# New slot tables for every stage of an eight-core two-layer block, and a new order of VectorE's work at the start of local attention

## The chip, the cores and the metric

One Trainium2 chip, eight cores, each with its own two of sixteen sequences. The cores exchange nothing. The metric is device microseconds of the slowest core, as a median of runs. Names of engines: PE is TensorE, DVE VectorE, ACT ScalarE, POOL GpSimd, SP SyncE.

## The reference, cut to what matters

Each sequence has 512 tokens of 128 features. Six residual stages follow one another, each on the layer norm of x:

```python
x = x + 0.5 * moe(norm(x))       # 8 experts, softmax gate, threshold 0.1
x = x + latent_attention(norm(x))  # 16 heads, keys and values through a latent of 32, causal
x = x + 0.5 * moe(norm(x))       # the same weights again
x = x + 0.5 * proto(norm(x))     # two nearest of 32 prototypes, rank-16 factors
x = x + local_attention(norm(x))   # 16 heads, windows of 16 rows, heads mixed by w_th
x = x + 0.5 * proto(norm(x))
```

## The kernel before

The program has two parts with a barrier between them: preparation and latent attention, then local attention. In each part one attention is the main work, and the mixture of experts (class `Moe`) and the prototype layer (class `Proto`) of the other sequence run beside it. One sequence is "batch" 0, the other batch 1.

**How the order is set.** Every engine runs the same nest of steps and slots, and at a slot of a step issues those pieces whose number in a table is this slot. The main work is issued so in `Latent` (8 slots a step, 37 steps, one step for one block of 128 queries and four heads) and in `Local` (16 slots a step, 19 steps, one step for a pair of windows of 32 queries). The tables are `PE_SCORE`, `ACT_EXP`, `DVE_MAX` and so on. Each engine works through its own list strictly in order, so an instruction that waits holds up all that stands behind it on that engine.

**The side work.** A `Side` object holds a list of ticks (65 for a mixture, 64 for a prototype layer, 23 for `Weights`, 45 for `Fold`), and `side.tick()` at the end of every slot runs as many of them as the ratio of list to slots asks for. `SIDE` gives the number of slots over which each list is spread, `SWITCH` the step of `Latent` at which the mixture and prototype layer of batch 0 begin. Within a mixture `LOW_AT`, `HIGH_AT`, `LOW_OUT`, `HIGH_OUT`, `PAIR_AT` and `ADD_AT` say at which tick the four token blocks' expert products (PE), their weighted sums (DVE L228 and ACT L305) and the additions of POOL (L335, L340, L347) come. In `Proto` the five tables at L416 do the same for its last part.

**Preparation.** `Prepare` turns weights on PE (L853, L861, L870) and copies them on ACT (L810, L815, L821) at the ticks `PE_AT` and `ACT_AT` while the mixture of batch 0 runs. `keep_warm` (L50) issues products of the identity matrix that nothing reads; `WARM_FIRST` and the `WARM` tables say how many, one before each of several pieces. A product is two records in the trace.

**Latent attention.** In step s PE scores block s in up to four packs of one bank each (L1497 and the mask L1499; blocks with three or four key tiles have four packs), DVE takes the negative maximum of a pack (L1285), ACT the exponentials (L1365) and DVE the reciprocal (L1290), POOL normalises block s - 1 (L1422), PE turns block s - 2 (L1509, in two halves, `PE_TURN_A` and `PE_TURN_B`), ACT and DVE copy it back (L1373, L1297), and PE attends block s - 3 (L1522). The packs share three banks. Turning, attending, projecting and the output projection share three others in the order of the list `jobs`, which the PE slots set; a piece that takes a bank waits until the piece three places ahead has been copied out of it. The three first projections of batch 1 (L1480, L1477) come in steps 12 to 14; their results are copied by ACT (L1353) and DVE (L1277, L1269).

**Local attention.** DVE first clears margins, sums the mixed value-output matrix over the heads (`M_sum`, L1818) and norms x (L119 to L168). PE turns the result, ACT copies it to `xnT` (L182), DVE makes the key windows (L1772), PE projects (L1946, L1950) and the steps begin. In a step PE scores (L1971, L1979), turns (L1992), attends (L2010, L2012) and every second step projects out (L2029); `BACK_BY_DVE` and `Z_BY_DVE` say which copies (L1712, L1723) DVE takes. The lines that wait ahead of the start are

```python
nc.vector.memset(self.xnT[:, :, :], 0.0).then_inc(self.cleared.sem, 1)
...
dve.wait_ge(*m.m1_ready)
nc.vector.tensor_reduce(self.M_sum[:, :], m.M1[:, :, :].rearrange("p h o -> p o h"), AX.X, ALU.add).then_inc(self.summed.sem, 1)
dve.wait_ge(m.proto.done.sem, m.proto.done.at(0))
norm.vector_stats(dve, 0, 0)
norm.vector_apply(dve, 0, 0)
windows(0)
```

## Time and profile before

| what | value |
|---|---|
| median of three runs | 473.73 us (470.76 to 511.23) |
| the profiled execution | 472.42 us |
| its span on the slowest core (core 5) | 470.9 us |
| spans of the eight cores | 463.3 to 470.9 us |
| mean granted PE clock, cores 0 to 3 and 4 to 7 (median) | 0.912 and 0.894 of full speed |
| busy: PE, DVE, ACT, POOL | 382.8, 230.2, 245.6, 161.7 us |

The span runs from the first to the last instruction of a core, the time lies 1.5 us above it. "Busy" counts a matmul from its start to its modelled end. "Idle before" is the time an engine stood still ahead of an instruction, with what ended the wait behind the arrow.

### The profile page before, as it was taken

How to read it: one execution, taken by the hardware profiler on the slowest of the kernel's cores; microseconds unless marked ns; L12 is line 12 of the kernel's file. 1: busy time of each engine (PE TensorE's matmuls, PEld its weight loads, DVE VectorE, ACT ScalarE, POOL GpSimd, SP SyncE). 2: the span in 40 equal slices, each digit the busy share in tenths (PEclk: the TensorE clock that was granted, in tenths of full speed). 3: DMA queues.
4: the chain of work that ended last, by engine and by line, in shares of the span. 5: the costliest groups of instructions: out<-in, count | busy, mean ns of one | idle time of the engine just before them, and what ended most of it. 6: DMA issues, size and time to landing. Idle time of an engine off the chain costs nothing. (4 is left out here: it accounts for less than half of the span.)

```text
span 470.9 us, 11336 instructions; the slowest of 8 cores (463.3 to 470.9 us)
## 1 busy us (share of the span) xinstructions
PE 382.8 (81%) x3659; PEld 284.7 (60%) x3659; DVE 230.2 (49%) x650; ACT 245.6 (52%) x884; POOL 161.7 (34%) x228
## 2 busy tenths in 40 slices
PE   4997558978979997997768078949889999889976
PEld 3883345646847675654556067527567787657935
DVE  2114546673564458765772734555264335443241
ACT  1224437885856786885832034645266557644121
POOL 4204105676544465667550010343031112221010
PEclk8699567999996999999999669979999999878867
DMA  6640002212153344120000000000000000000000
GB/s 155 131 155 8 0 14 76 53 41 59 34 157 113 79 163 119 30 63 3 1 1 0 1 1 2 0 3 2 1 2 3 2 1 3 2 1 1 3 22 22
DMA packets 20520, 18.01 MB, mean 38 GB/s; under 512 B 7536, under 2 KB 15536, under 8 KB 20208
## 3 DMA queue, kind: packets, MB, share of 16 engines
q1 hardware_dynamic: 17584, 13.10, 10.8%
q10 hardware_dynamic: 2880, 4.19, 2.8%
q8 instruction: 31, 0.51, 0.5%
q14 instruction: 25, 0.20, 0.1%
HBM read 7.32 MB, written 2.62 MB: 21 GB/s over the span
## 5 line engine op out<-in xcount | busy, mean ns | idle before, releaser
L1422 POOL TENSOR_TENSOR latent_p<-latent_p,latent_rinv 128x512 f32<-128x512 f32 (+1 forms) x96 | 83.6, 900 | 76.3 <-DVE latent_rinv L1290 76.2
L1365 ACT ACTIVATE latent_p<-bank,latent_nmax 128x128 f32<-128x128 f32 (+3 forms) x128 | 67.3, 538 | 24.8 <-DVE latent_nmax L1285 23.5
L1285 DVE TENSOR_REDUCE latent_nmax<-bank 128x1 f32<-128x384 f32 (+3 forms) x88 | 55.3, 637 | 36.5 <-PE bank L1499 36.4
L1497 PE MATMUL bank<-latent_stack,q_stack 128*128 128x128 f32 (+3 forms) x128 | 50.9, 446 | 8.2 <-DVE lat L1269 5.8
L1509 PE MATMUL bank<-ident,latent_p 128*128 128x128 f32 x320 | 45.6, 282 | 12.0 <-POOL latent_p L1422 5.3
L1881 ACT ACTIVATE local_p<-bank,local_nmax 128x65 f32<-128x65 f32 x128 | 38.8, 326 | 21.5 <-DVE local_nmax L1782 19.8
L1739 POOL TENSOR_TENSOR local_p<-local_p,local_rinv 128x256 f32<-128x256 f32 x32 | 19.8, 617 | 85.4 <-DVE local_rinv L1787 85.4
L1509 PEld LDWEIGHTS bank<-ident,latent_p 128*128 128x128 f32 x320 | 36.0, 145 | 17.3 <-issue 17.2
L1373 ACT COPY latent_pT<-bank 128x512 f32<-128x512 f32 x56 | 32.0, 591 | 18.2 <-PE bank L1509 17.7
L1497 PEld LDWEIGHTS bank<-latent_stack,q_stack 128*128 128x128 f32 x128 | 26.3, 208 | 17.8 <-issue 17.6
L363 PE MATMUL bank<-expert_w,moe_xnT 128*128 128x512 f32 x64 | 34.4, 626 | 1.9 <-DVE x_res L228 1.3
L2029 PE MATMUL bank<-M,local_zT 128*128 128x128 f32 x256 | 31.3, 283 | 0.0
L2029 PEld LDWEIGHTS bank<-M,local_zT 128*128 128x128 f32 x256 | 30.6, 200 | 0.0
L228 DVE SCALAR_TENSOR_TENSOR x_res<-bank,moe_w,x_res 128x128 f32<-128x128 f32 x64 | 22.2, 346 | 15.9 <-PE bank L363 11.4
L1499 PE MATMUL bank<-causal,identb 128*128 128x128 bf16 x128 | 29.7, 240 | 0.0
L1522 PE MATMUL bank<-latent_pT,lat 128*32 128x128 f32 x640 | 25.0, 284 | 5.6 <-ACT latent_pT L1373 3.8
L2012 PE MATMUL bank<-local_pT,xwin 64*128 64x512 f32 (+1 forms) x64 | 21.9, 585 | 7.6 <-ACT local_pT L1712 7.6
L1881 ACT ACTIVATION_READ_ACCUMULATOR local_p<-bank,local_nmax 128x1 f32 x128 | 27.6, 216 | 0.0
L1365 ACT ACTIVATION_READ_ACCUMULATOR latent_p<-bank,latent_nmax 128x1 f32 x128 | 27.1, 212 | 0.0
L305 ACT ACTIVATE moe_part<-bank,moe_w 128x128 f32<-128x128 f32 x64 | 19.0, 373 | 13.6 <-PE bank L363 12.5
L1522 PEld LDWEIGHTS bank<-latent_pT,lat 128*32 128x32 f32 x640 | 16.3, 112 | 14.2 <-issue 13.1
L575 ACT COPY proto_hwT<-bank 128x512 f32<-128x512 f32 x16 | 9.3, 586 | 27.6 <-PE bank L613 27.5
...
## 6 DMA issues: line engine op xcount, KB each, us to landing
...
```

The source lines that it names most:

```text
L228: nc.vector.scalar_tensor_tensor(xk, m.side[0][:, e * D:(e + 1) * D], w[:, k, e:e + 1], xk, ALU.mult, ALU.add).then_inc(mix.sem, 1)
L363: nc.tensor.matmul(m.side[half], self.xnT[:, k * P:(k + 1) * P], m.expert_w[:, half * L:(half + 1) * L], start=True, stop=True).then_inc(s ...
L1285: nc.vector.tensor_reduce(self.nmax[:, u % 2, j0:j1], self.scored(u, beat), AX.X, ALU.max, negate=True).then_inc(self.mx.sem, 1)
L1365: nc.scalar.activation(self.p[:, u % self.PBUFS, j, 0:n], self.scored(u, beat)[:, j - j0, :], ACT.Exp, bias=self.nmax[:, u % 2, j:j + 1], ...
L1373: nc.scalar.copy(self.pT[:, u % 2, k, :], self.bank(job)).then_inc(self.back[False].sem, 1)
L1422: last = nc.gpsimd.tensor_tensor(pu, pu, bc(self.rinv[:, u % 4, j:j + 2], 2, end - start), ALU.mult)
L1497: nc.tensor.matmul(bank[:, j - j0, :], self.qS[:, (b * NG + g) % 2, j, qb * P:(qb + 1) * P], self.latS[:, b, 0:(qb + 1) * P], start=True, ...
L1499: last = nc.tensor.matmul(bank[:, j - j0, qb * P:(qb + 1) * P], m.identb[:, :], m.causal[:, :], start=False, stop=True, skip_group_check=True)
L1509: last = nc.tensor.transpose(bank[:, j * P:(j + 1) * P], self.p[:, u % self.PBUFS, j, k * P:(k + 1) * P], m.ident[:, :])
L1522: last = nc.tensor.matmul(bank[j * LD:(j + 1) * LD, 0:P], self.lat[:, b, k, :], self.pT[:, u % 2, k, j * P:(j + 1) * P], start=(k == 0), s ...
L1881: last = nc.scalar.activation(self.p[:, v % self.PBUFS, g, u % 2 * KW:(u % 2 + 1) * KW], self.scored(u)[:, g, :], ACT.Exp, bias=self.nmax[ ...
L2029: last = nc.tensor.matmul(bank[:, 0:D], self.zT[:, h, k * P:(k + 1) * P], m.M1[:, h, :], start=False, stop=(h == H - 1))
```

## The change

All slot tables get new numbers. Besides, DVE's work at the start of the local part is put in another order, the sum `M_sum` is cut into two halves, and the waits on the cleared margins are moved to where they are needed. No computation is added or left out; the number of `keep_warm` products goes from 52 to 80. Of the tables three lines stand here for all:

```diff
-    WARM_FIRST, WARM = 9, (5, 3, 4, 0, 0, 6, 8, 0, 3, 0, 2)
+    WARM_FIRST, WARM = 24, (4, 3, 2, 0, 2, 5, 1, 4, 2, 2, 0)
...
-    PE_SCORE, PE_TURN_A, PE_TURN_B, PE_ATTEND, PE_PROJECT, PE_OUT = (0, 1, 4, 5), 0, 4, 3, 3, 7
+    PE_SCORE, PE_TURN_A, PE_TURN_B, PE_ATTEND, PE_PROJECT, PE_OUT = (0, 0, 1, 5), 0, 3, 4, 5, 4
...
-    ACT_EXP, ACT_COPY_A, ACT_COPY_B, ACT_Z, ACT_RAISE = (2, 4, 5, 6), 0, 5, 2, 5
+    ACT_EXP, ACT_COPY_A, ACT_COPY_B, ACT_Z, ACT_RAISE = (2, 4, 7, 7), 0, 3, 5, 6
```

Others that the prediction names: `Moe.WARM` (1, 2, 0, 2) to (0, 1, 5, 2), `Latent.WARM` (3, 4) to (16, 7), `SWITCH` 21 to 22, `SIDE` (87, 95, 128) to (81, 95, 126) in `Latent`; in `Local` the first three projection steps of batch 0 take three projections each where two took five and four, turning goes from slot 7 to 1, the output projection from 9 to 6, the exponentials from (2, 12) to (8, 11), `BACK_BY_DVE` from (0, False) to (0, 1), `Z_BY_DVE` from (0, 1) to (0, 0). The code that changes:

```diff
+        def sum_M(half):
+            at = slice(half * D // 2, (half + 1) * D // 2)
+            nc.vector.tensor_reduce(self.M_sum[:, at], m.M1[:, :, at].rearrange("p h o -> p o h"), AX.X, ALU.add).then_inc(self.summed.sem, 1)
+
+        dve.wait_ge(m.proto.done.sem, m.proto.done.at(0))
+        norm.vector_stats(dve, 0, 0)
         nc.vector.memset(self.xnT[:, :, :], 0.0).then_inc(self.cleared.sem, 1)
-        nc.vector.memset(self.qk[:, :, :, 1, 0:QW], 0.0).then_inc(self.cleared.sem, 1)
+        norm.vector_apply(dve, 0, 0)
         nc.vector.memset(self.x_first[:, :, :], 0.0).then_inc(self.cleared.sem, 1)
         nc.vector.memset(self.x_const[:, :, 0:1], 0.0).then_inc(self.cleared.sem, 1)
         nc.vector.memset(self.zT[:, :, 0:1], 0.0).then_inc(self.cleared.sem, 1)
+        nc.vector.memset(self.qk[:, :, :, 1, 0:QW], 0.0).then_inc(self.cleared.sem, 1)
         dve.wait_ge(*m.m1_ready)
-        nc.vector.tensor_reduce(self.M_sum[:, :], m.M1[:, :, :].rearrange("p h o -> p o h"), AX.X, ALU.add).then_inc(self.summed.sem, 1)
-        dve.wait_ge(m.proto.done.sem, m.proto.done.at(0))
-        norm.vector_stats(dve, 0, 0)
-        norm.vector_apply(dve, 0, 0)
+        sum_M(0)
         windows(0)
+        sum_M(1)
...
-                act.wait_ge(self.cleared.sem, 5)
+                act.wait_ge(self.cleared.sem, 1)
...
-                    pe.wait_ge(self.summed.sem, 1)
+                    pe.wait_ge(self.summed.sem, 2)
...
-        pe.wait_ge(self.cleared.sem, 5)
         turn_norm(0)
+        pe.wait_ge(self.cleared.sem, 5)
```

What this does to the order of instructions is shown at three places.

**PE, start of the program, before.** L50 are `keep_warm` products, L177 and L378 belong to the mixture of batch 0, L853 and L861 turn and multiply weights, L363 are expert products.

```order
L50 MATMUL bank<-ident 128x128 x9
L177 MATMUL bank<-ident,moe_xn 128x128 x4
L375 MATMUL bank<-gate_b,ident 128x32
L378 MATMUL bank<-gate_w,moe_xnT 128x8 x4
L50 MATMUL bank<-ident 128x128 x5
L853 MATMUL bank<-ident,latent_p 128x128 x4
L50 MATMUL bank<-ident 128x128 x3
L853 MATMUL bank<-ident,latent_p 128x128 x4
L50 MATMUL bank<-ident 128x128 x4
L853 MATMUL bank<-ident,latent_p 128x32 x16
L50 MATMUL bank<-ident 128x128
L363 MATMUL bank<-expert_w,moe_xnT 128x512
```

The same place of the changed kernel:

```order
L50 MATMUL bank<-ident 128x128 x24
L177 MATMUL bank<-ident,moe_xn 128x128 x4
L375 MATMUL bank<-gate_b,ident 128x32
L378 MATMUL bank<-gate_w,moe_xnT 128x8 x4
L50 MATMUL bank<-ident 128x128 x4
L853 MATMUL bank<-ident,latent_p 128x128 x4
L50 MATMUL bank<-ident 128x128 x3
L853 MATMUL bank<-ident,latent_p 128x128 x4
L50 MATMUL bank<-ident 128x128 x2
L853 MATMUL bank<-ident,latent_p 128x32 x8
L363 MATMUL bank<-expert_w,moe_xnT 128x512
```

Fifteen more products stand ahead of the first norm, and fewer between the pieces behind it. From the gate (L378) to the bias product (L390, further on) it was 27, and is 21.

**PE, the change of batch (steps 13 and 14 of `Latent`), before.** L1480 with Wdown is the projection whose result DVE writes to `latent_stack`, L1497 with 128x256 are the scores of step 13, with 128x384 those of step 14, L1509 the turning.

```order
L1480 MATMUL bank<-latent_xnT,Wdown 128x512
L1497 MATMUL bank<-latent_stack,q_stack 128x256
L1499 MATMUL bank<-causal,identb 128x128
L1497 MATMUL bank<-latent_stack,q_stack 128x256
L1499 MATMUL bank<-causal,identb 128x128
L1509 MATMUL bank<-ident,latent_p 128x128 x8
L1497 MATMUL bank<-latent_stack,q_stack 128x384
L1499 MATMUL bank<-causal,identb 128x128
L1509 MATMUL bank<-ident,latent_p 128x128 x4
```

The same place of the changed kernel:

```order
L1480 MATMUL bank<-latent_xnT,Wdown 128x512
L1497 MATMUL bank<-latent_stack,q_stack 128x384
L1499 MATMUL bank<-causal,identb 128x128
L1497 MATMUL bank<-latent_stack,q_stack 128x384
L1499 MATMUL bank<-causal,identb 128x128
L1509 MATMUL bank<-ident,latent_p 128x128 x4
L1497 MATMUL bank<-latent_stack,q_stack 128x384
L1499 MATMUL bank<-causal,identb 128x128
L1522 MATMUL bank<-latent_pT,lat 32x128 x16
L1497 MATMUL bank<-latent_stack,q_stack 128x384
L1499 MATMUL bank<-causal,identb 128x128
L1477 MATMUL bank<-Wdown,latent_xnT 128x32 x4
```

The projection now comes last in its step. The piece three places behind it in the list of banks was the turning L1509 x4 of step 14, and is now the next projection, L1477, at the end of step 14. In every step with four packs the second pack now stands ahead of the turning.

**DVE, start of the local part, before** (from the clearing of `local_xnT` to the key windows; L119 to L168 are the norm):

```order
L1812 MEMSET local_xnT 128x1088
L1813 MEMSET local_qk 128x16x32
L1814 MEMSET local_x_first 128x256
L1815 MEMSET local_x_const 128x2
L1816 MEMSET local_zT 128x16
L1818 TENSOR_REDUCE local_M_sum<-M 128x128
L119 BN_STATS local_bn<-x_res 128x6 x4
```

The same place of the changed kernel, from the last operation of the statistics on (six more stand ahead of it, L119 to L137):

```order
L144 SCALAR_TENSOR_TENSOR local_var_eps<-local_sums 128x4
L1818 MEMSET local_xnT 128x1088
L168 TENSOR_SCALAR local_xn<-x_res,local_mean,local_rstd 128x128 x4
L1820 MEMSET local_x_first 128x256
L1821 MEMSET local_x_const 128x2
L1822 MEMSET local_zT 128x16
L1823 MEMSET local_qk 128x16x32
L1814 TENSOR_REDUCE local_M_sum<-M 128x64
L1772 TENSOR_SCALAR kwin<-local_xnT 128x16x32 x2
L1814 TENSOR_REDUCE local_M_sum<-M 128x64
```

The norm stands ahead of the clearing and of the sum, whose halves lie before and behind the key windows.

## Rows read from the trace of the kernel before

**Rows 1.** Windows by stage: us, busy us (records) of PE, PEld, DVE, ACT, POOL, clock, DMA.
```profile
69.00:257.00 188.00, 160.86 (x1480) 115.08 (x1480) 113.58 (x278) 129.79 (x426) 103.86 (x126) 0.95 0.23 63
257.00:284.00 27.00, 13.32 (x64) 11.21 (x62) 13.53 (x39) 5.19 (x9) 3.29 (x3) 0.68 0.00 1
284.00:341.00 57.00, 46.12 (x476) 31.99 (x475) 27.04 (x87) 27.63 (x120) 14.40 (x23) 0.94 0.01 2
341.00:441.00 100.00, 91.78 (x1278) 73.70 (x1277) 42.38 (x130) 54.36 (x248) 19.91 (x29) 0.92 0.01 2
```

**Rows 2.** Timeline of PE, preparation and latent start: start us, us, instruction [idle before].
```profile
2.80 3.70 PE L50 MATMUL bank<-ident 128*128 128x128 f32 x18 [2.80 <-POOL ident L760]
9.18 1.02 PE L177 MATMUL bank<-ident,moe_xn 128*128 128x128 f32 x4 [2.69 <-DVE moe_xn L168]
12.78 0.61 PE L375 MATMUL bank<-gate_b,ident 128*128 128x32 f32 x2 [2.58 <-DMA expert_w<-in_L_ffn_expert_w]
...
14.90 2.48 PE L50 MATMUL bank<-ident 128*128 128x128 f32 x10
...
28.66 2.05 PE L50 MATMUL bank<-ident 128*128 128x128 f32 x16
...
49.96 1.09 PE L177 MATMUL bank<-ident,latent_xn 128*128 128x128 f32 x4 [4.49 <-DVE latent_xn L168]
```

**Rows 3.** Window 24 to 36 us, same columns as group 1.
```profile
24.00:36.00 12.00, 12.00 (x96) 9.33 (x96) 1.62 (x4) 3.18 (x10) 1.18 (x2) 1.00 0.45 141
```

**Rows 4.** Timeline of DVE and POOL at the start of the local part.
```profile
261.55 0.96 DVE L1812 MEMSET local_xnT<- 128x1088 f32 x1 [1.16 <-DVEq L2191]
...
263.27 3.56 DVE L1818 TENSOR_REDUCE local_M_sum<-M 128x128 f32<-128x2048 f32 x1
...
266.75 0.86 DVE L119 BATCH_NORM_STATS2 local_bn<-x_res 128x6 f32<-128x128 f32 x4
...
269.90 1.11 DVE L168 TENSOR_SCALAR local_xn<-x_res,local_mean,local_rstd 128x128 f32<-128x128 f32 x4 [1.26 <-POOL local_rstd L157]
...
268.79 1.01 POOL L157 TENSOR_TENSOR local_rstd<-local_var_eps,neg_half 128x4 f32<-128x4 f32 x1 [26.34 <-DVE local_var_eps L144]
```

**Rows 5.** Timeline from 60 to 100 us: DVE and POOL side by side.
```profile
73.44 0.19 DVE L264 TENSOR_TENSOR moe_logits<-moe_exp,moe_small 128x32 f32<-128x32 f32 x1
73.74 1.01 DVE L267 TENSOR_TENSOR moe_logits<-moe_logits,moe_exp 128x32 f32<-128x32 f32 x1
...
73.66 2.04 POOL L1422 TENSOR_TENSOR latent_p<-latent_p,latent_rinv 128x512 f32<-128x512 f32 x2 [2.03 <-DVE latent_rinv L1290]
```

**Rows 6.** Timeline of PE and DVE at the change of batch, and window 139.9 to 147.9.
```profile
139.90 1.08 PE L1509 MATMUL bank<-ident,latent_p 128*128 128x128 f32 x4 [3.01 <-DVE latent_stack L1277]
...
138.25 1.39 DVE L1277 TENSOR_TENSOR latent_stack<-bank,latent_stack 32x512 fp32r<-32x512 f32 x2 [1.69 <-ACT latent_stack L1353]
...
139.90:147.90 8.00, 8.00 (x58) 6.50 (x59) 3.67 (x8) 3.43 (x10) 2.04 (x2) 0.50 0.52 163
```

**Rows 7.** Waits of PE from 69 to 257 us: us in total, times, longest.
```profile
PE bank L1509 <- POOL latent_p L1422: 5.3, 4, 1.8
PE bank L1522 <- ACT latent_pT L1373: 3.8, 4, 1.8
...
PE bank L1497 <- ACT latent_p L1365: 1.9, 6, 0.6
```

**Rows 8.** Waits of PE from 284 to 441 us.
```profile
PE bank L2012 <- ACT local_pT L1712: 7.6, 6, 1.9
```

**Rows 9.** The page's costliest groups: busy us, mean ns of one, idle before.
```profile
L1365 ACT ACTIVATE latent_p<-bank,latent_nmax 128x128 f32<-128x128 f32 (+3 forms) x128 | 67.3, 538 | 24.8 <-DVE latent_nmax L1285 23.5
L1285 DVE TENSOR_REDUCE latent_nmax<-bank 128x1 f32<-128x384 f32 (+3 forms) x88 | 55.3, 637 | 36.5 <-PE bank L1499 36.4
...
L1365 ACT ACTIVATION_READ_ACCUMULATOR latent_p<-bank,latent_nmax 128x1 f32 x128 | 27.1, 212 | 0.0
...
L1373 ACT COPY latent_pT<-bank 128x512 f32<-128x512 f32 x56 | 32.0, 591 | 18.2 <-PE bank L1509 17.7
```

More of the change, by code:

```diff
@@ L189 @@
     TICKS = 65
-    WARM = (1, 2, 0, 2)
-    LOW_AT, HIGH_AT, LOW_OUT, HIGH_OUT, PAIR_AT, ADD_AT = (27, 41, 52, 56), (34, 40, 47, 54), (29, 46, 53, 57), (34, 40, 47, 56), (41, 43, 56, 57), (57, 57, 62, 62)
+    WARM = (0, 1, 5, 2)
+    LOW_AT, HIGH_AT, LOW_OUT, HIGH_OUT, PAIR_AT, ADD_AT = (26, 44, 50, 59), (33, 41, 47, 55), (31, 46, 54, 61), (37, 44, 49, 55), (43, 51, 53, 59), (48, 53, 59, 64)
     def __init__(self, nc, sb, m):
@@ L415 @@
     LAST = 2 * NB - 1
-    WEIGH_AT, DOWN_AT, TURN_AT, BACK_AT, UP_AT = (42, 46, 47, 59), (29, 46, 50, 57), (49, 53, 58, 61), (45, 57, 61, 63), (60, 62, 62, 62)
+    WEIGH_AT, DOWN_AT, TURN_AT, BACK_AT, UP_AT = (42, 48, 52, 56), (36, 46, 48, 54), (47, 50, 55, 57), (45, 60, 62, 63), (56, 58, 61, 62)
     def __init__(self, nc, sb, m):
@@ L660 @@
 class Prepare:
-    PE_AT = (17, 19, 21, 21, 30, 32, 33, 39, 42, 53, 61)
-    WARM_FIRST, WARM = 9, (5, 3, 4, 0, 0, 6, 8, 0, 3, 0, 2)
-    ACT_AT = (18, 27, 28, 28, 31, 36, 36, 49, 57, 58, 65)
+    PE_AT = (18, 22, 26, 28, 28, 35, 36, 36, 49, 55, 57)
+    WARM_FIRST, WARM = 24, (4, 3, 2, 0, 2, 5, 1, 4, 2, 2, 0)
+    ACT_AT = (18, 21, 22, 31, 36, 36, 39, 48, 51, 59, 61)
     def __init__(self, nc, m, a, latent, weights):
@@ L1115 @@
     PROLOGUE = 16
-    WARM = (3, 4)
-    FIRST_STEPS, SWITCH = 8, 21
-    SIDE = (87, 95, 128)
-    PE_SCORE, PE_TURN_A, PE_TURN_B, PE_ATTEND, PE_PROJECT, PE_OUT = (0, 1, 4, 5), 0, 4, 3, 3, 7
-    ACT_EXP, ACT_COPY_A, ACT_COPY_B, ACT_Z, ACT_RAISE = (2, 4, 5, 6), 0, 5, 2, 5
-    DVE_MAX, DVE_COPY_A, DVE_COPY_B, DVE_LOWER, DVE_INVERT, DVE_ADD = (0, 3, 5, 6), 2, 7, 5, 0, 0
+    WARM = (16, 7)
+    FIRST_STEPS, SWITCH = 8, 22
+    SIDE = (81, 95, 126)
+    PE_SCORE, PE_TURN_A, PE_TURN_B, PE_ATTEND, PE_PROJECT, PE_OUT = (0, 0, 1, 5), 0, 3, 4, 5, 4
+    ACT_EXP, ACT_COPY_A, ACT_COPY_B, ACT_Z, ACT_RAISE = (2, 4, 7, 7), 0, 3, 5, 6
+    DVE_MAX, DVE_COPY_A, DVE_COPY_B, DVE_LOWER, DVE_INVERT, DVE_ADD = (1, 3, 3, 7), 2, 5, 6, 2, 0
     POOL_NORMALISE = 4
@@ L1578 @@
     PBUFS, TBUFS = 2, 2
-    NORM_STEP, PER_STEP = 4, (5, 4)
+    NORM_STEP, PER_STEP = 4, (3, 4)
     AFTER = 10
     WARM = (0, 0)
-    SIDE = (84, 131)
+    SIDE = (86, 136)
     SLOTS = 16
-    PE_SCORE, PE_TURN, PE_ATTEND, PE_OUT, PE_PROJECT = 0, 7, 11, 9, (0, 5, 5, 5, 5)
-    ACT_EXP, ACT_BACK, ACT_Z, ACT_PROJECT = (2, 12), 7, (12, 13), (3, 4, 6, 6, 15)
-    DVE_MAX, DVE_INVERT, DVE_BACK, DVE_Z, DVE_ADD, DVE_PROJECT = (0, 5), (10, 13), 7, (5, 15), 12, (0, 5, 7, 9, 15)
-    POOL_NORMALISE = (12, 14)
-    BACK_BY_DVE, Z_BY_DVE = (0, False), (0, 1)
+    PE_SCORE, PE_TURN, PE_ATTEND, PE_OUT, PE_PROJECT = 0, 1, 11, 6, (0, 5, 5, 5, 7)
+    ACT_EXP, ACT_BACK, ACT_Z, ACT_PROJECT = (8, 11), 6, (13, 14), (1, 8, 8, 12, 12)
+    DVE_MAX, DVE_INVERT, DVE_BACK, DVE_Z, DVE_ADD, DVE_PROJECT = (5, 9), (13, 15), 7, (6, 9), 15, (6, 9, 11, 15, 15)
+    POOL_NORMALISE = (11, 11)
+    BACK_BY_DVE, Z_BY_DVE = (0, 1), (0, 0)
     def __init__(self, nc, m):
@@ L2030, in project_out @@
                 last.then_inc(self.o.sem, 1)
+        turn_norm(0)
         pe.wait_ge(self.cleared.sem, 5)
-        turn_norm(0)
         for n in range(NC + 1):
```

1 line of the change is left out of this document (added).

## The prediction

> **What bounds the kernel now.** I read the windows by stage first, because the stages have different limits [rows 1]. The reader is to see that PE is busy for 160.9 of 188 us in the steps of latent attention and for 91.8 of 100 us in the second half of local attention, and only 13.3 of 27 us where the local part starts. So in the steady steps a new order can win at most PE's idle time, 27 and 8 us, and a clock that falls. At the two starts chains of several engines decide. I then read the timelines of PE and DVE at these starts [rows 2, 4], then the place in the latent steps where the clock falls [rows 6], and last PE's waits by cause [rows 7, 8].
>
> **The change part by part.** The terms are made against the profiled execution, 472.4 us, which lies 1.3 us under the median of 473.7.
>
> *A. DVE's order at the start of the local part: -5.2 us.* DVE clears and sums from 261.55 and starts the norm at 266.75 [rows 4], and PE has nothing to do before the normed x comes. In the new order the norm comes first, so it starts at 261.55, 5.2 us earlier. The clearing of `local_xnT` (0.96 us) moves between the statistics and the scaling, where DVE waits 1.26 us for POOL's 1.01 us anyway. The half sums, 3.56 / 2 = 1.8 us each, lie where DVE waits for PE's turning and ACT's copy, and behind the windows, where PE's projections run for DVE's first copy. If that cover were gone, one half would come back: -3.4 us is the upper end, -5.2 the lower.
> At this place a rule speaks against the change. DVE's sum of two small tensors took 1.01 us beside a POOL operation on tensors, and one of the same shape 0.19 us just before POOL's began [rows 5], so some DVE work is held by POOL, and the clearing is put beside POOL's 1.01 us. By the Trainium skill, "GPSIMD Engine Reference", in the table of the engine's properties, the two engines contend when DVE's instruction reads two SBUF tensors or runs in a two-port mode. A clearing reads none, so by the rule it isn't held; held as long as POOL runs it would end 0.96 us later and the term would be -4.2.
>
> *B. Preparation: -2.0 us.* 24 products of the identity stand first instead of 9. Nine took 3.70 us; a later run of 16 records (8 products) took 2.05 us at full clock, 0.26 us a product, and 10 records at the slow clock 2.48 us, 0.50 a product [rows 2]. Fifteen more at full clock are 3.9 us: PE is then free at 10.4 us instead of 6.5, and the turning that started at 9.18 starts at 10.4. It is faster at full clock, and what follows waited for a DMA until 12.78 [rows 2], so this costs about nothing. If all 24 ran slow (12.0 us, to 14.8) the turning would come 5.6 us late; less the 2.3 us of the next sentence but one that is +3.3, the upper bound. From there PE works without a break (12.00 of 12 us from 24 to 36) [rows 3], so what leaves its list shortens the stage: six products fewer between gate and bias, three of them in the slow stretch: 3 x 0.50 + 3 x 0.26 = 2.3 us. One new wait, that of the expert product right behind the turned weights for ACT's small copy, I take at 0.3 us. If the clock also stays up over the first wait, the ten records take 1.3 us for 2.48, and with the pieces around them I estimate two more us: -4 is the lower bound.
>
> *C. Start of latent attention: -0.4 us.* 16 products (4.1 us) instead of 3 fill a gap in which PE stood 4.49 us [rows 2]. They end ahead of the normed x. With the clock up, the turning would take about half of its 1.09 us, and the first projection would give as much: an estimate of 1 us together; DVE does two more scalings ahead of `lat`, 0.6 us. Bounds -1.4 and +0.6.
>
> *D. Change of batch: -4.5 us.* PE stood 3.01 us because the turning needs the bank of the projection that DVE copies at 138.25 to 139.64 behind ACT; then, having stood, PE ran its next 8.0 us at 0.50 of the clock, without idling [rows 6]. In the new order the piece that needs this bank stands at the end of the next step, behind four packs, a turning and an attending, over 4 us later. The wait goes (3.0 us); of the 8 us at half clock up to 4 would go. I take 1.5 of these, as ACT and POOL have then to keep up. Bounds 0 (another wait comes in the same step) and -7.
>
> *E. Other waits of the latent steps: -1.5 us.* PE waited 5.3 us for POOL's normalising, 3.8 for ACT's copies ahead of attending, 1.9 for the exponentials [rows 7]. The second pack now stands ahead of the turning, so POOL has one pack more time; ACT's second copies move ahead of the last exponentials. What is late next are the exponentials: packs three and four come at the last slot, and PE's second pack of the next step needs the third. I take a quarter of 5.3 + 3.8 less what is lost there. Bounds: -9.1 (both waits gone) and the second rival below.
>
> *F. More `keep_warm` where PE is busy: +1.8 us.* Batch 1's norm has 7 for 4, the second mixture 5 for 0, the first 1 for 2: 7 more x 0.26 us. They lie on PE, which is the bound there. Bounds 0 and +1.8.
>
> *G. Side work of batch 0 a step later: +1.5 us.* A step is 188 / 37 = 5.1 us. The prototype layer ends the latent part, and it starts nearly a step later while the steps before are lighter. SP's list of transfers is in the same order, and the q_stack transfers keep over a step of slack. Bounds -3 and +5.1.
>
> *H. Local steps: -1.5 us.* PE waited 7.6 us for ACT's copies ahead of attending, in six places [rows 8]. In the four steps with batch 1's projections turning now comes ahead of them and they cover the copy; in the others the order on PE stays. Two of six waits are about 2.5 us, less something for the turning that now waits for POOL right behind the scores. Eight copies more fall to ACT, which is busy 54 of 100 us [rows 1], so they are covered; uncovered they cost 8 x 0.59 = 5 [rows 9]. Bounds -4 and +5.
>
> Sum: -5.2 - 2.0 - 0.4 - 4.5 - 1.5 + 1.8 + 1.5 - 1.5 = -11.8 us; 472.4 - 11.8 = 460.6 us.
>
> **The rivals.**
>
> *R1, only the fixed order counts.* The steps are bound by PE's own work, and a wait that goes in one place comes back in the next, as each engine has the same work as before. For it: the steps in the local half leave 8 us idle at most [rows 1], and the side work is a chain of its own. Against it: the wait of 3 us with its slow clock is a single place that the new order clears. Time: 472.4 - 5.2 (A) - 1.0 (half of B) + 1.8 (F) = 468.0 us. Within 2%.
>
> *R2, slower: the second pack waits for the exponentials.* 16 of 32 blocks have four packs. Now PE's second pack of a step needs the third exponential of the step before, which ACT does at its last slot, behind the copy of the attended block, and the turning stands behind this pack. So where PE waits, POOL's finished work waits too. The price is at most a maximum, an exponential and its read: 0.64 + 0.54 + 0.21 = 1.4 us [rows 9] in each of 16 steps, 22 us. It decides from (11.8 + 1.5) / 16 = 0.83 us a step, where all other gains are used up. At the full price: 472.4 - 11.8 + 1.5 + 22.2 = 484.3 us. Against it: PE has a projection, a side product or the first pack to do meanwhile, and waited only 1.9 us in all for exponentials so far [rows 7].
>
> *R3, all waits go.* D at -7, E at -7, B at -4, and the others as above: 472.4 - 5.2 - 4 - 0.4 - 7 - 7 + 1.8 + 1.5 - 1.5 = 449.6 us, say 450. For it: DVE, ACT and POOL are all busy for under 70% of the latent steps [rows 1], so that nothing else stands at once in PE's place.
>
> *R4, the later side work costs.* G at its bound of +5.1 and H at 0: 460.6 + 3.6 + 1.5 = 465.7 us, within 2%. The part after the last block is a chain of the prototype layer alone, in which nothing hides a later start.
>
> **How the numbers follow.** Forecast 0.47, R1 0.22, R4 0.12, R3 0.13, R2 0.06. Two per cent is about what a measurement of this kernel can tell from no change; against 473.7 that is 464.3 us. The forecast's own spread is some 5 us, so about 0.10 of its 0.47 lie above 464.3. Faster by over 2%: 0.37 + 0.13 + 0.05 of R1 and R4 together = 0.55; slower by over 2%: 0.05; within: 0.40. The range reaches from R3 (450) to a little above R1 (471), which leaves out R2 and half of R3's spread.
>
> **What would show each step right or wrong.** A: DVE's scaling of x (L168) starts about 3.2 us after DVE's first operation there, where it was 8.35 (261.55 to 269.90) [rows 4]. B: the bias product L390 starts 2 us earlier and L177 at about 10.4. C: PE's clock ahead of L1480. D: no wait of 3 us between L1480 with Wdown and L1477, and no window of 8 us at 0.50 there. E: waits of L1509 and L1522 under 9.1 us in total, and those of L1497 on ACT not above some 4. G: the time from PE's last output projection (L1532) to the barrier. H: the waits of L2012. The prediction is wrong if the latent steps (69 to 257 us before) aren't shorter by at least 3 us, or if the local start gains under 4.

## The result, and the profile after

The changed kernel takes 466.29 us (median of 4 runs, 463.02 to 467.03), the kernel before 473.56 us on the same chip (4 runs). The ratio is 0.9861, 95% interval 0.9817 to 0.9904: faster by 1.4%, and within 2%. The profiled execution took 463.02 us, its slowest core 461.5 us. In some executions of either kernel a die, or part of it, ran slower; ratios leave these out, and for e2, e4 and e9 below too few others are left for a ratio, so their stages are read, for e2 on the four cores (0, 1, 4, 5) that did not.

The forecast was 460.6 us. Time and sign came out near it, but not by its steps. The table holds the stages as medians over the eight cores, read from the timelines of PE and DVE in the profiled executions; the change is the difference of the two medians. (Taken core by core first, the third row is -2.6, the others are within 0.1.)

| stage, us | before | after | change | forecast |
|---|---|---|---|---|
| start to the turning of latent's norm (L177) | 48.8 | 53.8 | +5.0 | B: -2.0 |
| to the first score (L1497) | 13.0 | 12.9 | -0.1 | C: -0.4 |
| to the barrier ahead of the local part | 197.3 | 194.3 | -3.0 | D to G: -2.7 |
| to the first local projection | 14.0 | 8.6 | -5.4 | A: -5.2 |
| to the last local output projection | 166.6 | 158.2 | -8.4 | H: -1.5 |
| to the end | 27.1 | 26.6 | -0.5 | none |

The stages give -12.4 us, the profiled execution 9.4 (472.4 to 463.0): the slowest core sets the time, and the cores, whose spans lay within 7.6 us of one another before (463.3 to 470.9), now lie within 9.9 (451.6 to 461.5).

The last two rows make the gain look larger than the change made it. In this profile of before, cores 2 to 7 ran the end of the program at a lower clock than cores 0 and 1, and span 469.2 to 470.9 us, where most cores of before in the later series span 463 to 468. The same 24 products, last in the program, on core 0 and on core 6 of before:
```profile
457.00 2.84 PE L619 MATMUL bank<-AT,proto_hwT 128*128 128x128 f32 x24
...
463.59 3.38 PE L619 MATMUL bank<-AT,proto_hwT 128*128 128x128 f32 x24
```
Cores 0 and 1 of before take 164.1 and 163.9 us for the row of H and 24.4 and 26.0 for the last; the other six take 166.4 to 167.1 and 27.1 to 28.1. Against core 0 the changed kernel gains 5.9 us in the row of H and loses 2.2 in the last, so the two together are worth some 4 us and not 8.9.

*Windows by stage, core 6 (the slowest)*, against [rows 1]; the columns are the same.
```profile
28.00:44.00 16.00, 16.00 (x69) 10.82 (x68) 0.69 (x1) 3.74 (x12) 1.63 (x3) 0.50 0.06 14
74.00:262.00 188.00, 164.19 (x1509) 116.39 (x1508) 112.41 (x279) 131.72 (x437) 103.84 (x126) 0.97 0.23 63
262.00:288.00 26.00, 16.66 (x139) 13.75 (x137) 14.71 (x42) 5.94 (x11) 3.29 (x3) 0.80 0.00 1
341.00:432.00 91.00, 85.30 (x1235) 69.26 (x1229) 37.75 (x124) 55.91 (x253) 20.01 (x29) 0.98 0.01 2
```
The first row is the loss: PE is busy for all of 16 us at 0.50 of the clock, where the kernel before ran at 1.00 [rows 3]. The last row is the largest gain: 91 us for 100, PE idle for 5.7 us instead of 8.2, and the clock at 0.98 instead of 0.92 [rows 1]; part of this is the low clock of six cores of before, as core 0 had 0.97 there:
```profile
341.00:441.00 100.00, 91.69 (x1243) 74.17 (x1243) 43.69 (x141) 54.97 (x249) 20.92 (x30) 0.97 0.01 2
```

*Timeline of PE in the preparation, core 6*, against [rows 2].
```profile
2.79 7.32 PE L50 MATMUL bank<-ident 128*128 128x128 f32 x48 [2.79 <-POOL ident L760]
9.96 0.60 PE L177 MATMUL bank<-ident,moe_xn 128*128 128x128 f32 x4
12.78 0.38 PE L375 MATMUL bank<-gate_b,ident 128*128 128x32 f32 x2 [2.22 <-ACT moe_xnT L182]
...
23.13 1.97 PE L861 MATMUL bank<-latent_p 64*128 64x32 f32 x16
25.03 0.33 PE L383 MATMUL bank<-ident,moe_w 128*128 128x128 f32 x1
25.86 1.10 PE L363 MATMUL bank<-expert_w,moe_xnT 128*128 128x512 f32 x2 [0.50 <-ACT moe_wT L321]
26.79 2.22 PE L50 MATMUL bank<-ident 128*128 128x128 f32 x10
28.94 3.62 PE L861 MATMUL bank<-latent_p 64*128 64x32 f32 x16
32.49 0.79 PE L50 MATMUL bank<-ident 128*128 128x128 f32 x2
...
38.92 2.08 PE L390 MATMUL bank<-expert_b,moe_wT 128*128 128x512 f32 x2
```
The first L861 block takes 1.97 us and the second, the same 16 products, 3.62: between them the clock fell from 2.4 to 1.2 GHz. PE was not quite without a gap there. The expert product L363 now stands right behind the turning L383 whose copy it needs, and waits 0.50 us for ACT; the kernel before has no such wait, as PE is busy for all 12 us of [rows 3]. Not all cores fare so. These are the windows from 28 to 36 us of core 0 and core 2, whose instructions are the same:
```profile
28.00:36.00 8.00, 7.85 (x65) 5.70 (x65) 0.69 (x1) 2.96 (x9) 1.47 (x3) 1.00 0.12 30
...
28.00:36.00 8.00, 8.00 (x43) 6.90 (x43) 0.00 (x0) 2.15 (x7) 1.18 (x2) 0.50 0.09 24
```
On core 5 the clock fell at the wait, came back, and fell a second time while PE was busy without a gap:
```profile
26.00:28.00 2.00, 2.00 (x8) 1.48 (x7) 0.00 (x0) 0.00 (x0) 0.00 (x0) 0.50 0.31 82
28.00:32.00 4.00, 4.00 (x40) 3.56 (x38) 0.00 (x0) 1.24 (x5) 0.00 (x0) 0.93 0.05 9
32.00:36.00 4.00, 4.00 (x28) 3.05 (x24) 0.00 (x0) 1.32 (x3) 1.18 (x2) 0.50 0.04 11
```
Over the eight cores the clock from 28 to 36 us is 1.00, 0.71, 0.50, 1.00, 0.71, 0.71, 0.50, 0.71, and latent's norm is turned at 50.2, 54.2, 57.5, 50.2, 53.9, 53.7, 57.7 and 53.7 us: the cores at 1.00 first, those at 0.50 last. Before, all eight had 1.00 and turned it at 48.0 to 50.0 us. So about 1.4 of the 5.0 us are there without any slow clock (50.2 for 48.8, the later gate), and the rest goes with the slow clock.

*Timeline of DVE and POOL at the start of the local part, core 6*, against [rows 4].
```profile
265.95 0.88 DVE L119 BATCH_NORM_STATS2 local_bn<-x_res 128x6 f32<-128x128 f32 x4 [0.98 <-DVEq L2197]
...
268.03 0.96 DVE L1818 MEMSET local_xnT<- 128x1088 f32 x1 [0.18 <-DVE local_var_eps L144]
269.12 1.12 DVE L168 TENSOR_SCALAR local_xn<-x_res,local_mean,local_rstd 128x128 f32<-128x128 f32 x4
...
271.00 1.76 DVE L1814 TENSOR_REDUCE local_M_sum<-M 128x64 f32<-128x1024 f32 x1
...
268.01 1.01 POOL L157 TENSOR_TENSOR local_rstd<-local_var_eps,neg_half 128x4 f32<-128x4 f32 x1 [21.89 <-DVE local_var_eps L144]
```
The scaling of x starts 3.17 us after DVE's first operation (8.35 before), and the clearing beside POOL takes the 0.96 us that it took alone.

*Timeline of PE at the change of batch, core 6*, against [rows 6].
```profile
143.62 1.10 PE L1480 MATMUL bank<-latent_xnT,Wdown 128*128 128x512 f32 x2
...
146.45 0.41 PE L1497 MATMUL bank<-latent_stack,q_stack 128*128 128x384 f32 x1 [0.76 <-ACT latent_p L1365]
...
148.56 0.41 PE L1497 MATMUL bank<-latent_stack,q_stack 128*128 128x384 f32 x1 [0.61 <-ACT latent_p L1365]
148.88 1.03 PE L1477 MATMUL bank<-Wdown,latent_xnT 128*128 128x32 f32 x8
```
The wait of 3.01 us is gone, and L1477 runs at full clock.

*Waits of PE in the latent steps (74 to 262 us), core 6*, against [rows 7].
```profile
PE bank L1497 <- ACT latent_p L1365: 8.6, 14, 1.7
PE bank L1509 <- POOL latent_p L1422: 3.0, 4, 1.2
...
PE bank L1497 <- DMA q_stack<-q_low: 1.5, 1, 1.5
...
PE bank L1522 <- ACT latent_pT L1373: 0.5, 2, 0.3
```
The waits for POOL and for ACT's copies fell from 9.1 us to 3.5; those for exponentials rose from 1.9 to 8.6, and scores now also wait for a transfer, which they did on no core before.

*Waits of PE in the later local steps (341 to 432 us), core 6*, against [rows 8]; L2018 is L2012 of before, L1977 is L1971.
```profile
PE bank L2018 <- DVE local_pT L1712: 3.8, 3, 2.3
PE bank L1977 <- ACT local_p L1887: 1.3, 2, 0.9
```
All six waits for ACT's copies (7.6 us) are gone, on all eight cores; three for DVE's copies (3.8 us) have come.

### The profile page after: what moved, and what is told of

Read it like the earlier page. It is cut to its first block and busy times, and to the rows that moved or that the text cites. A ratio compares the mean times of both kernels' runs of the same rounds, so it can differ in the third digit from the quotient of the medians.

```text
span 461.5 us, 11443 instructions; the slowest of 8 cores (451.6 to 461.5 us)
## 1 busy us (share of the span) xinstructions
PE 389.4 (84%) x3715; PEld 291.7 (63%) x3715; DVE 223.2 (48%) x643; ACT 247.9 (54%) x892; POOL 162.1 (35%) x228
## 5 line engine op out<-in xcount | busy, mean ns | idle before, releaser
L1497 PE MATMUL bank<-latent_stack,q_stack 128*128 128x128 f32 (+3 forms) x128 | 50.5, 445 | 16.9 <-ACT latent_p L1365 8.6
L1509 PE MATMUL bank<-ident,latent_p 128*128 128x128 f32 x320 | 44.3, 280 | 4.8 <-POOL latent_p L1422 3.0
L1497 PEld LDWEIGHTS bank<-latent_stack,q_stack 128*128 128x128 f32 x128 | 25.5, 202 | 26.7 <-issue 26.2
L1509 PEld LDWEIGHTS bank<-ident,latent_p 128*128 128x128 f32 x320 | 35.9, 144 | 7.8 <-issue 7.4
L363 PE MATMUL bank<-expert_w,moe_xnT 128*128 128x512 f32 x64 | 35.6, 655 | 2.8 <-ACT moe_wT L321 1.6
L228 DVE SCALAR_TENSOR_TENSOR x_res<-bank,moe_w,x_res 128x128 f32<-128x128 f32 x64 | 22.4, 349 | 17.8 <-PE bank L363 13.1
L50 PE MATMUL bank<-ident 128*128 128x128 f32 x160 | 27.1, 331 | 3.8 <-POOL ident L760 2.8
L50 PEld LDWEIGHTS bank<-ident 128*128 128x128 f32 x160 | 25.2, 240 | 6.5 <-issue 6.4
L1723 ACT COPY local_zT<-bank 128x512 f32<-128x512 f32 x32 | 17.4, 604 | 18.3 <-PE bank L2018 18.0
```

The lines of the kernel that those rows point to most:

```text
L50: nc.tensor.matmul(bank[:, 0:P], m.ident[:, :], m.ident[:, :], start=True, stop=True)
L363: nc.tensor.matmul(m.side[half], self.xnT[:, k * P:(k + 1) * P], m.expert_w[:, half * L:(half + 1) * L], start=True, stop=True).then_inc(s ...
L1497: nc.tensor.matmul(bank[:, j - j0, :], self.qS[:, (b * NG + g) % 2, j, qb * P:(qb + 1) * P], self.latS[:, b, 0:(qb + 1) * P], start=True, ...
L1509: last = nc.tensor.transpose(bank[:, j * P:(j + 1) * P], self.p[:, u % self.PBUFS, j, k * P:(k + 1) * P], m.ident[:, :])
```

## The experiments

The tables of the change are class constants, so one class can be set back alone. Two bases occur: "changed" is the changed kernel, "e1" is the changed kernel with the old preparation. This is what the stages came to, as medians over the cores (e2: over four).

| kernel | latent turned | first score to barrier | barrier to projection | local steps | ratio to before |
|---|---|---|---|---|---|
| before | 48.8 | 197.3 | 14.0 | 166.6 | 1 |
| changed | 53.8 | 194.3 | 8.6 | 158.2 | 0.9861 |
| e1 | 49.8 | 194.8 | 8.6 | 158.0 | 0.9747 |
| e2 | 48.2 | 198.4 | 8.6 | 164.9 | none |
| e3 | 54.0 | 194.5 | 8.6 | 172.6 | 1.0171 |
| e4 | 54.1 | 201.8 | 8.6 | 158.2 | none |
| e5 | 52.9 | 195.3 | 8.6 | 158.1 | 0.9842 (2 runs) |
| e6 | 53.4 | 197.7 | 8.6 | 158.2 | 0.9846 (2 runs) |
| e7 | 50.0 | 195.3 | 8.6 | 159.6 | 0.9788 (2 runs) |
| e9 | 49.3 | 197.2 | 8.6 | 165.2 | none |
| e10 | 49.8 | 196.4 | 8.6 | 158.4 | 0.9707 |
| e11 | 49.1 | 202.3 | 8.6 | 161.6 | 0.9963 |
| e12 | 49.3 | 201.9 | 8.6 | 158.1 | 0.9919 |
| e13 | 50.1 | 196.5 | 8.6 | 158.3 | 0.9805 |

How far such a stage can be trusted is seen in the changed kernel alone: from the first score to the barrier its eight cores, with the same instructions, take 192.6 to 197.5 us; before it was 196.5 to 197.6. So differences under some 3 us in that column settle nothing, and those of 7 do. In the column of the local steps the 166.6 of before holds the low clock of its six cores; 164 (its cores 0 and 1) to 165 (e2, e9) is what the old tables take without it.

**e1: the old preparation**
```diff
-    PE_AT = (18, 22, 26, 28, 28, 35, 36, 36, 49, 55, 57)
-    WARM_FIRST, WARM = 24, (4, 3, 2, 0, 2, 5, 1, 4, 2, 2, 0)
+    PE_AT = (17, 19, 21, 21, 30, 32, 33, 39, 42, 53, 61)
+    WARM_FIRST, WARM = 9, (5, 3, 4, 0, 0, 6, 8, 0, 3, 0, 2)
```
(ACT_AT likewise.)

> The changed kernel with the tables of the preparation (PE_AT, WARM_FIRST, WARM, ACT_AT of Prepare) as before. T1 (these tables cost the 5 us by which the norm of latent turns later, 53.8 against 48.8 us): that turning is back at 49 to 50 us, the granted clock is at 1.00 from 20 to 44 us on all cores, and the time is 461 to 462 us. Rival (the gate's later DMA and the tables of the mixture or the 16 keep_warm ahead of latent cost it): the turning stays at 52 to 54 us and the time at 465 to 467 us.

459.14 us, ratio 0.9747 (0.9684 to 0.9809). The clock from 20 to 44 us is 1.00 on all cores. Core 2, from 28 to 36 us, now:
```profile
28.00:36.00 8.00, 7.84 (x51) 4.20 (x49) 1.36 (x3) 4.59 (x13) 2.82 (x5) 1.00 0.05 11
```
T1 holds: the new tables of the preparation cost 4 us ahead of latent's norm, and 1.1% of the time (0.9861 against 0.9747, two series of runs). The time is lower than the 461 to 462 us expected.

**e2: the new local start alone**
```diff
 all tables of the change set back; sum_M in halves, norm ahead of the clearing, waits on `cleared` split: kept
```


> The kernel before with only the new code at the start of the local half (DVE's order, the two half sums, the split wait); all tables as before. T4 (term A stands by itself): the stretch from the barrier to the first local projection is 8.6 us for 14.0, the time 468 to 469 us, ratio 0.989 to 0.991. Rival (the gain was partly the tables'): stretch over 10 us, ratio over 0.993.

The stretch is 8.6 us on every core. One run, 466.12 us, can be set against the median of before, 471.9 us: 0.988. Term A stands by itself, and this piece alone comes near the 0.9861 of the whole change.

**e3: the old local tables**
```diff
-    NORM_STEP, PER_STEP = 4, (3, 4)
+    NORM_STEP, PER_STEP = 4, (5, 4)
...
-    PE_SCORE, PE_TURN, PE_ATTEND, PE_OUT, PE_PROJECT = 0, 1, 11, 6, (0, 5, 5, 5, 7)
+    PE_SCORE, PE_TURN, PE_ATTEND, PE_OUT, PE_PROJECT = 0, 7, 11, 9, (0, 5, 5, 5, 5)
```
(and the lines of ACT, DVE, POOL, SIDE and of who copies.)

> The changed kernel with the tables of Local as before. T2 (the new local slots are worth the 7.6 us by which the steps after the first local norm are shorter, 90.9 for 98.5 us): that stretch is back at 98 us and the time is 473 to 474 us. Rival (the stretch is shorter since the clock stays up whatever the slots, or by the new start): it stays at 91 to 94 us, time 466 to 469.

477.29 us, ratio 1.0171 (1.0089 to 1.0253), slower than expected: the local steps take 172.6 us, 14.4 more than with the change and 6.0 more than before (7.7 more than e2).

**e4: the old latent slots**
```diff
-    FIRST_STEPS, SWITCH = 8, 22
+    FIRST_STEPS, SWITCH = 8, 21
...
-    PE_SCORE, PE_TURN_A, PE_TURN_B, PE_ATTEND, PE_PROJECT, PE_OUT = (0, 0, 1, 5), 0, 3, 4, 5, 4
+    PE_SCORE, PE_TURN_A, PE_TURN_B, PE_ATTEND, PE_PROJECT, PE_OUT = (0, 1, 4, 5), 0, 4, 3, 3, 7
```
(and SIDE and the lines of ACT and DVE.)

> The changed kernel with the tables of Latent (slots, SWITCH, SIDE) as before, its keep_warm and the mixture's tables as changed. T3 (the latent slots are worth 6 us between the first and the last score, and cost 2.8 between the last score and the barrier): first to last score takes 171 us for 167, last score to barrier 26 for 28.7, the time 468 to 471. Rival (it was the mixture's tables and the keep_warm that made the latent steps shorter): those two stretches stay as in the changed kernel and the time at 465 to 467 us.

First to last score takes 174.8 us, 3.8 more than T3 gave, and the stretch to the barrier 201.8: 7.5 us more than with the change and 4.5 more than before. So here too a half of the change costs more than none of it.

**e5 and e6: which numbers of the preparation**
```diff
 e5  -    WARM_FIRST, WARM = 24, (4, 3, 2, 0, 2, 5, 1, 4, 2, 2, 0)
     +    WARM_FIRST, WARM = 24, (4, 3, 2, 0, 2, 6, 8, 4, 2, 2, 0)
 e6  +    WARM_FIRST, WARM = 9, (4, 3, 2, 0, 2, 5, 1, 4, 2, 2, 0)
```


> The changed kernel with two numbers of the preparation's WARM as before: the keep_warm groups around the second L861 block are 12 and 16 products instead of 10 and 2; places, WARM_FIRST (24) and all else as changed. T1a (the clock falls there because the narrow 64x32 products have too few full ones around them): granted clock 1.00 from 28 to 44 us on all cores, norm of latent turned at 50 to 52 us instead of 53.8, time 462 to 463 us. T1b (the clock falls because of what happened before, 24 keep_warm and the later gate, or the other places): clock 0.50 to 0.84 there on most cores as in the changed kernel, turning at 54 to 58 us, time 466 or more.

> The changed kernel with WARM_FIRST 9 for 24, the 10 other numbers of WARM and the places as changed. T1a (the two groups around L861 decide): the gate is back at 12.2 us (13.4), but the clock still falls from 28 to 44 us on most cores and the norm of latent turns at 52.5 to 57. T1b (the 24 keep_warm at the start and the later gate decide): clock 1.00 there, turning at 48 to 49 us.

e5: 463.5 us (2 runs), turning at 52.9. Core 2, from 26 to 28 and from 28 to 36 us:
```profile
26.00:28.00 2.00, 2.00 (x10) 1.56 (x9) 0.00 (x0) 0.00 (x0) 0.00 (x0) 0.58 1.01 315
...
28.00:36.00 8.00, 8.00 (x79) 6.96 (x79) 0.00 (x0) 2.56 (x7) 1.18 (x2) 1.00 0.13 32
```
The clock is 0.88 to 1.00 from 28 to 36 us and 1.00 on all cores from 36 to 44. But it falls here too, on all eight cores, behind the same wait of 0.50 us: it is 0.57 to 0.81 from 24 to 28 us. So the two groups around L861 decide whether it comes back and stays, not whether it falls; they cost PE nearly what they save, and the turning comes 0.9 us earlier instead of 2 to 4. e6: 463.7 us (2 runs), gate back at 12.0 us, clock 0.63 to 0.71 on seven cores from 28 to 36, turning at 53.4. The 24 products at the start delay the gate by 1.4 us and are not the cause of the slow clock.

**e13: the new places alone**
```diff
 changed, with
+    WARM_FIRST, WARM = 9, (5, 3, 4, 0, 0, 6, 8, 0, 3, 0, 2)
```


> The changed kernel with WARM_FIRST and all of the preparation's WARM as before; the places of its pieces (PE_AT, ACT_AT) as changed. It differs from e1 by these places alone and turned latent's norm at 49.8 us there, against 53.8 with the change, 52.9 in e5, 53.4 in e6. T1a in full (the keep_warm numbers alone cost the 4 us): clock 1.00 from 28 to 44 us on all cores, turning at 49.5 to 50.5, time as e1's, 458 to 460 us (ratio 0.971 to 0.977). T1c (the places cost the 1.5 to 2 us that e5 left over): clock 1.00, turning at 51 to 52.5, time 460.5 to 462.

462.45 us, ratio 0.9805 (0.9729 to 0.9881), between the two, with an interval that overlaps both. The turning is back at 50.1 us in the median, 0.3 more than in e1, and the clock is 0.93 to 1.00 from 28 to 36 us on seven cores; on core 2 it is 0.50, and there the turning comes at 54.7. So beside the new places the `keep_warm` numbers carry nearly all of the median loss; the new numbers beside the old places were not tried.

What the places do is seen from 24 to 28 us. In the eight kernels with the old places (before, e1, e2, e7, e9 to e12) PE doesn't stand there, and the clock is 1.00 on all 64 cores. In the six with the new ones (changed, e3 to e6, e13) L363 waits 0.50 us for ACT's copy on all 48 cores, and the clock falls behind it on 43 of them. Here it is 0.57 to 0.83 on seven cores and is back by 32 us on all but core 2. So the places bring the fall and the numbers decide how long it lasts. That it is the wait that brings it, and not the narrow products that the new places put around it, was not tried alone.

**e7: all copies of turned local probabilities by ACT** (base e1)
```diff
-    BACK_BY_DVE, Z_BY_DVE = (0, 1), (0, 0)
+    BACK_BY_DVE, Z_BY_DVE = (0, 0), (0, 0)
```


> The kernel of e1 (changed, with the old preparation) with all copies of turned local probabilities by ACT; in the changed kernel every second one is DVE's (before: all ACT's). T2a (the new order, with turning in slot 1 right behind the scores, is what shortened the local steps): last projection of batch 0 to last output projection takes 91 to 93 us, as with the change (90.9; before 98.5). T2b (the copy taken from ACT is what shortened them, as ACT's copies were what attending waited for): 95 to 99 us, with waits of L2018 on ACT's local_pT back at 6 us or more.

The stretch is read from PE's turning behind batch 0's last L619 to the last output projection: 92.9 us (e1 90.8, before 98.5, but 95.8 on cores 0 and 1 of before and in e2 and e9). *Waits of PE in that stretch, core 4:*
```profile
PE bank L1977 <- ACT local_p L1887: 4.5, 4, 1.6
PE bank L2018 <- ACT local_pT L1712: 2.1, 3, 0.8
```
T2a: of the 5.0 us between 95.8 and 90.8, 2.9 are left without DVE's copies, and go to the other tables. The copy that DVE took over is worth 2.1 us; without it the products that open the next step (L1977) wait for ACT's exponentials. The run doesn't tell PE's order from ACT's.

**e9: the move at the change of batch alone** (base e2)
```diff
-    PE_SCORE, PE_TURN_A, PE_TURN_B, PE_ATTEND, PE_PROJECT, PE_OUT = (0, 1, 4, 5), 0, 4, 3, 3, 7
+    PE_SCORE, PE_TURN_A, PE_TURN_B, PE_ATTEND, PE_PROJECT, PE_OUT = (0, 1, 4, 5), 0, 4, 3, 5, 7
```
(ACT_RAISE and DVE_LOWER from 5 to 6.)

> The kernel of e2 (before, with the new local start) with the piece that holds the batch change moved as the change does: PE_PROJECT from slot 3 to 5, ACT_RAISE and DVE_LOWER from 5 to 6; other slots as before. T3a (this move alone removes the 3 us wait and the slow clock behind it): first to last score takes 168 to 169.5 us for 172.2. T3b (the wait goes and others take its place, the gain of the latent steps is that of the packs' and copies' slots): 171 to 173 us.

171.3 us from first to last score (e2: 172.5). *Timeline of PE there, core 1:*
```profile
140.58 1.24 PE L1522 MATMUL bank<-latent_pT,lat 128*32 128x128 f32 x32 [2.12 <-DVE latent_pT L1297]
...
142.92 1.86 PE L1477 MATMUL bank<-Wdown,latent_xnT 128*128 128x32 f32 x8
```
The wait of 3.0 us goes, and in the same step attending waits 2.12 us for DVE's copy, on all eight cores; the slow clock follows it (L1477 in 1.86 us on all eight, 1.03 at full clock). Behind the wait of before it was there on five cores only (1.92 us, and 1.08 on cores 0, 2 and 3). T3b. Before took 171.5 us, so that the 1.2 us between e2 and e9 can't be told from nothing.

**e10: the old `keep_warm` of latent** (base e1)
```diff
-    WARM = (16, 7)
+    WARM = (3, 4)
```


> The kernel of e1 with Latent's WARM (3, 4) for (16, 7): 13 pairs of keep_warm fewer ahead of the turned norm of batch 0, 3 fewer at batch 1's. C as predicted: the turning stays at 50 us (the products lie in a gap), the stretch from it to the first score is 0.6 to 1 us longer than e1's 12.2, the time 459.5 to 460.5. Rival (they cost PE time, as the gap left behind them was 1.6 us only): turning earlier by up to 1 us, time 458 to 459.

The turning stays at 49.8 us and the way from it to the first score takes 13.6 us for 12.2, so the 16 products are worth 1.4 us there. The time is 458.37 us, ratio 0.9707 (0.9685 to 0.9729), not longer than e1's: 1.4 us on this path don't show in the time of the slowest core. The time is the rival's, the stages are not.

**e11: the old tables of the mixture** (base e1)
```diff
-    WARM = (0, 1, 5, 2)
-    LOW_AT, HIGH_AT, ... = (26, 44, 50, 59), (33, 41, 47, 55), ...
+    WARM = (1, 2, 0, 2)
+    LOW_AT, HIGH_AT, ... = (27, 41, 52, 56), (34, 40, 47, 54), ...
```


> The kernel of e1 (changed, with the old preparation) with Moe's tables (WARM, places of the mixture's pieces) as before; latent and local slots, SIDE and Proto's places as changed. From the first score to the barrier before the local half it took 194.4 us in e1, 197.2 before, 202.1 with the old latent slots beside the new mixture's places (e4). T5a (slots and places belong together, the new places fit the new slots): that stretch is 197 us or more, the time 461 to 464 us. T5b (the new places and keep_warm of the mixture cost by themselves, 4.9 us of e4): 190 to 192 us and a time of 455 to 457. In both the norm of latent should turn at 48.8 for 50.0 us if the mixture's places delayed it there.

469.07 us, ratio 0.9963 (0.9918 to 1.0009): 202.3 us from first score to barrier and 3.6 us more in the local steps. T5a, by more than expected. The turning of latent's norm moves from 49.8 to 49.1 us, less than the cores of e1 lie apart (48.4 to 50.4), so whether the mixture's places are part of what is left there isn't shown.

**e12: the switch of the side work a step earlier** (base e1)
```diff
-    FIRST_STEPS, SWITCH = 8, 22
-    SIDE = (81, 95, 126)
+    FIRST_STEPS, SWITCH = 8, 21
+    SIDE = (81, 95, 128)
```


> The kernel of e1 with the side work that holds the prototype layer of batch 0 starting at step 21 and spread over 128 slots, as before (changed: step 22, 126 slots). G as predicted (the later start costs at the end of the latent part, since the prototype chain ends it): first score to barrier 192 to 193.5 us for 194.4, of which last score to barrier 26.5 to 27.5 for 28.6, time 457 to 458. Rival (the chain follows the attention's last steps, not its own start, or denser side work slows the steps by as much): 194 to 196 us, time 459 to 461.

466.29 us, ratio 0.9919 (0.9886 to 0.9951). 457 to 461 us were expected. From last score to barrier it is shorter, as predicted and by more (25.7 us), but the steps before take 176.4 us for 166.1. *Timeline and waits of PE, core 6:*
```profile
235.36 0.89 PE L177 MATMUL bank<-ident,proto_xn 128*128 128x128 f32 x4 [2.41 <-DVE proto_xn L168]
...
PE bank L1497 <- DMA q_stack<-q_low: 4.7, 1, 4.7
...
PE bank L177 <- DVE proto_xn L168: 2.4, 1, 2.4
```
PE reaches the turning of the prototype norm before DVE has it, and the steps wait with it: 2.1 to 2.5 us on all eight cores. The transfer's 4.7 us are seen on core 6 alone (0 to 2.4 on the others), which ends last. That explains part of the 10 us. Most of the rest is the clock: from first to last score PE stands 21.1 us (e1 18.4), but is busy 155.4 us with the same products that take 147.3 in e1, at a clock of 0.89 to 0.94, where e1 has 0.93 to 0.97. e11 has the same two parts (20.8 and 153.2 us). What keeps the clock lower I have not separated.

## Why the prediction came out as it did

*A, right.* -5.4 for -5.2, on every core and in e2 alone. All its parts show: the norm first, the scaling 3.17 us later, the half sums (1.76 us) under cover. The clearing, which reads no SBUF tensor, took 0.96 us beside POOL's 1.01. This trace agrees with the rule in the table of the engine's properties in the Trainium skill's "GPSIMD Engine Reference".

*B, wrong in sign: +5.0 for -2.0, outside its bounds.* Four steps of it failed. First, "One new wait, that of the expert product right behind the turned weights for ACT's small copy, I take at 0.3 us": a wait of this kind came, 0.50 us long, but I priced its length and not the clock, which fell behind it in every kernel with the new places (43 of 48 cores) and in none with the old. Second, "what leaves its list shortens the stage": with fewer filler products the clock did not come back to stay, and PE's next 16 us ran at 0.50 on two cores (e5, e13). I had reckoned with a clock that rises, not with one that falls; it stood at 1.00 there [rows 3], and I took that as given. Third, "this costs about nothing": I read core 5, the only one on which the gate waited for a DMA (until 12.78 us). On the seven others of before it waited 2.22 us for ACT's copy of this very turning, so a later turning moves the gate (12.2 to 13.4; e6 gives it back). Fourth, the same core was one of three with a slow clock from 12 to 20 us, so that the two further us of my lower bound were there to be had on three cores only; in the changed kernel the clock there is 0.57 to 0.79 on all eight.

*C, the gain of the products right, that of the whole stretch not.* The 16 products do win 1.4 us (e10), but in the changed kernel the stretch is 12.9 for 13.0; after the old preparation it is 12.2. It goes with the clock in the first 4 us behind the turning: 12.2 us on core 1, which has 1.00, and 13.6 on cores 2 and 6, which have 0.50. Cores 0 and 3, which B's slow clock spared, have 0.62 and 0.61 and take 13.1, so B's slow clock is not the reason, and the 16 products don't make this clock safe.

*D, right about this place, wrong as a term.* The wait went, but alone the move is worth 1.2 us at most for 4.5 (e9): the other bound that I named, "another wait comes in the same step", is what happens. I had also read one core: the slow clock behind the wait was there on five of eight. *E* was cut by a quarter for its new waits; in fact more than half of the 9.1 us went (3.5 are left) and 6.7 us of waits for exponentials and 1.5 for the transfer came, more than went. This is R2's mechanism, at 14 waits of 0.6 us in place of 16 of 1.4. *F* was not tried alone. *G, wrong in sign beside the other new tables:* at its own place, from last score to barrier, it costs 2.8 us (28.7 for 25.9; I had 1.5), but put a step back in e12 the side work costs 7 us in all. I had priced only the end of the stage, and not that the steps ahead wait for the prototype norm when it is asked for too early, nor their clock. The four terms give -2.7, and -3.0 was measured, in a column in which 3 us settle nothing: an agreement of sums whose parts don't hold. The mark that I had set, latent steps shorter by at least 3 us, is just met by the medians and just missed core by core (2.6).

*H, the right direction, mis-sized: -8.4 for -1.5,* and some -6 against cores 0 and 1 of before. I expected two of six waits to go; all six went, and three of 3.8 us for DVE's copies came. I had looked at PE's order alone, which changes in four steps. On ACT the copy of the turned probabilities now stands ahead of both sets of exponentials in every step (slots 6, then 8 and 11; before 7, between 2 and 12); that this is what cleared the other four I infer from the tables, it was not tried alone. And while ACT has eight copies more in number, it gave up half of those that attending waits for (e7: 2.1 us). Of the 7.7 us in the later part, 2.7 are the low clock of six cores of before: its cores 0 and 1 take 95.8 us there, and so do e2 and e9 with the old tables. The other 5.0 go with the new tables. After the last output projection, where I forecast nothing, 2.2 us are lost against core 0 of before: PE waits 3.97 us for DVE's `proto_w` (L637), where it waited 1.92.

*The sum.* The stages' -12.4 is near the forecast of -11.8 by luck: B came out 7.0 us worse, H 6.9 better, and of the better 2.7, and as much in the last row, are the low clock of before. Without it the stages give some -7, which is near what the medians of the runs give (7.3; the profiled executions 9.4). A alone is -5.4 of these, and e2 has 0.988 (one run) for the 0.9861 of the whole: the new tables taken together added little, as the preparation took back what the latent and local ones gave (0.9747 without it). R1 and R4, both within 2%, come nearer in number (468.0 and 465.7, for 466.3 measured) than the forecast. R1's cause, that a wait which goes in one place comes back in the next, is what D and E show in the latent steps, where PE stands 18.5 us for 22.1; it does not hold for the local ones. R4's cause is there at its own place (2.8 us), but the steps ahead pay it back. R3 is refuted by the exponentials; its sum is also off by one, as its terms give 450.6 and not 449.6.

*What stays open.* Old and new tables mixed are worse than either whole, in three places: old latent slots beside the new rest (201.8 us; all old 197.3, all new 194.3), old mixture beside new slots (202.3), old local tables beside the new mixture and prototype places (172.6; all old 166.6, all new 158.2). If the places of the prototype layer are set back together with the mixture's (to e11, that is), the engines' orders don't fit at all: they wait for one another without end, and there is no time to report. That the tables depend on one another is shown. Which pair of places meets in each, I have read only for e12.

The best version tried is the changed kernel with the old preparation: 0.9747, and 0.9707 with latent's old `keep_warm` (in another series of runs, the intervals overlap).
